# Three score banks used in turn, one bank shared by fillers and attention values, and a new order inside the step

**Profiler page.** One profiled execution on the slowest core, in us unless ns is written; L12 is line 12 of the kernel. 1 busy time (PEld: TensorE's weight loads), 2 busy tenths in 40 slices (PEclk: granted clock), 3 DMA queues, 4 the chain that ended last, 5 costly groups with the idle time before them and its releaser, 6 DMA issues.

```text
span 1933.1 us, 58651 instructions
## 1 busy us (share of the span) xinstructions
PE 1756.7 (91%) x18680; PEld 1333.7 (69%) x18680; DVE 1401.0 (72%) x5605; ACT 1335.6 (69%) x4530; POOL 930.2 (48%) x1933
## 2 busy tenths in 40 slices
PE   3999999999999999999999999999999999999985
PEld 3677677667776767776776767667667777777764
DVE  5778776677887667877766887767778777766654
ACT  2667776666777766777666777666777766678762
POOL 2444555444555444555544455444455545444432
PEclk8999999999999999999999999999999999999997
DMA  6000100000010010010010020010010000000000
GB/s 169 34 2 2 47 2 2 19 33 2 2 47 2 2 50 2 2 47 2 2 49 2 2 47 2 2 50 2 2 39 10 2 9 9 2 2 2 2 1 11
DMA packets 52978, 34.67 MB, mean 18 GB/s; under 512 B 21552, under 2 KB 50096, under 8 KB 51888
## 3 DMA queue, kind: packets, MB, share of 16 engines
q1 hardware_dynamic: 52656, 30.64, 6.1%
HBM read 30.11 MB, written 0.52 MB: 16 GB/s over the span
## 4 chain that ended last, share of the span: by engine, by line
PE 61%; DVE 17%; ACT 12%; issue 9%; POOL 1%; DVEq 1%; DMA 0%; SPq 0%; ACTq 0%; POOLq 0%
PE scores L498 18%; PE att L559 13%; ACT probs L754 11%; DVE scores L874 7%; PE q_ps L523 7%; PE turned L538 5%; PE proj L602 5%; DVE min_u L874 4%; PE out_ps L578 3%; PE proj L631 2%; DVE v L939 2%; PE proj L626 2%; PE proj L593 1%; PE proj L606 1%; PE proj L611 1%
## 5 line engine op out<-in xcount | busy, mean ns | idle before, releaser
L1134 POOL TENSOR_SCALAR probs<-probs,row_inv 128x256 f32<-128x256 f32 x1536 | 723.0, 488 | 911.6 <-DVE row_inv L884 911.6
L754 ACT ACTIVATE probs<-scores,min_u 128x256 f32<-128x256 f32 x1536 | 705.3, 475 | 37.3 <-DVE min_u L874 15.2
L773 ACT ACTIVATE q_hi<-q_ps 128x256 fp32r<-128x256 f32 (+1 forms) x384 | 188.3, 490 | 424.5 <-PE q_ps L523 424.5
L874 DVE CUSTOM_DVE_ANT_0 scores<-scores,neg_self 128x256 f32<-128x256 f32 x768 | 303.3, 456 | 229.1 <-PE scores L498 220.4
L874 DVE CUSTOM_DVE_ANT_0 scores<-scores,neg_cross 128x256 f32<-128x256 f32 x768 | 302.9, 456 | 180.2 <-PE scores L498 179.3
L754 ACT ACTIVATION_READ_ACCUMULATOR probs<-scores,min_u 128x1 f32 x1536 | 318.7, 207 | 0.0
L538 PE MATMUL turned<-ident,probs 64*128 64x64 f32 x6144 | 277.3, 230 | 1.0 <-issue 1.0
L889 DVE COPY probsT<-turned 128x512 f32<-128x512 f32 x384 | 257.0, 669 | 2.4 <-PE turned L538 2.4
L538 PEld LDWEIGHTS turned<-ident,probs 64*128 64x128 f32 x6144 | 224.0, 139 | 48.3 <-issue 2.0
L762 ACT ACTIVATE probsT<-turned 128x512 f32<-128x512 f32 x384 | 235.0, 612 | 1.4 <-PE turned L538 1.4
L895 DVE TENSOR_TENSOR q_lo<-q_ps,q_hi 128x256 fp32r<-128x256 f32 (+1 forms) x384 | 210.6, 548 | 9.0 <-ACT q_hi L773 9.0
(11 more groups left out here) (189 smaller groups left out, 3324.9 us busy)
## 6 DMA issues: line engine op xcount, KB each, us to landing
w_qkv<-in_sa_kv SPq DMA_DIRECT2D x6, 1024.0 KB, 7.6
w_qkv<-in_sa_q SPq DMA_DIRECT2D x6, 512.0 KB, 4.0
w_o<-in_sa_ow SPq DMA_DIRECT2D x6, 512.0 KB, 4.1
cw<-in_ca_qT SPq DMA_DIRECT2D x6, 512.0 KB, 6.4
cw<-in_ca_ow SPq DMA_DIRECT2D x6, 512.0 KB, 7.5
cw<-in_ca_kvT SPq DMA_DIRECT2D x24, 128.0 KB, 4.3
w_up<-in_ff_w SPq DMA_DIRECT2D x6, 256.0 KB, 3.0
w_down<-in_ff_w SPq DMA_DIRECT2D x6, 256.0 KB, 3.7
```

The lines of the kernel that those rows point to most:

```text
L754: e = nc.scalar.activation(probs[:, slot, r, :], scores[:, j, r, :], ACT.Exp, bias=min_u[:, slot, r:r + 1], scale=-1.0, accum_out=row_sum[ ...
L773: nc.scalar.activation(q_hi[:, s % 4, 0:n, :], q_ps[:, 0:n, :], ACT.Copy).then_inc(q_hi_taken, 1)
L874: d = nc.vector.tensor_tensor_reduce(out=scores[:, j, r, :], in0=scores[:, j, r, :], in1=neg_cross[:, b, :] if cross else neg_self[:, b, r ...
L1134: g = nc.gpsimd.tensor_scalar(probs[:, slot, r, :], probs[:, slot, r, :], row_inv[:, slot, r:r + 1], 1.0, ALU.mult, ALU.mult)
```

**Timings so far.**

| what | value |
|---|---|
| time, median of 3 (range) | 1936.99 us (1936.95 to 1938.97) |
| profiled execution, its span | 1934.87 us, 1933.1 us |
| busy: TensorE, its weight loads | 1756.7 us (91%), 1333.7 us (69%) |
| busy: VectorE, ScalarE, GpSimd | 1401.0 us (72%), 1335.6 us (69%), 930.2 us (48%) |
| granted TensorE clock, mean | 0.985 |
| scores of self pairs, first and last start | 17.0 and 1702.7 us |
| scores of cross pairs, first and last start | 192.6 and 1845.6 us |
| one cross step without a filler, scores to next scores | 1171.81 to 1175.87 us, 0.42 us of it idle |
| one self step with a value filler | 1001.63 to 1006.93 us, 0.42 us of it idle |

**Task.**

```python
def mha(s, t, kv_w, q_w, o_w, o_b, mask):              # H = 16 heads of D = 64
    k, v = split(s @ kv_w)
    q = t @ q_w
    scores = einsum('bhqd,bhkd->bhqk', q, k) * D ** -0.5
    scores = where(mask == 0, -1e9, scores)
    o = einsum('bhqk,bhkd->bhqd', softmax(scores), v)
    return o.reshape(b, s, H * D) @ o_w + o_b

def layer(t):                                          # 6 layers
    tn = ln(t, norm_g, norm_b); t = mha(tn, tn, *self_weights, tgt_mask) + t
    tn = ln(t, norm_g, norm_b); t = mha(src, tn, *cross_weights, src_mask) + t
    tn = ln(t, pre_g, pre_b);   t = t + relu(tn @ w1 + b1) @ w2 + b2
```

**Change tried.** A third bank holds scores: heads take the three banks in turn, and the first matmul of a pair waits for one exponential fewer, except in the first pair of a layer. The bank comes from att, which now is the same bank as proj; the filler waits for the attention values to be taken out, and the values wait for the filler to be taken out. On TensorE the filler moves ahead of the turn. On ScalarE the filler's copy moves between the two heads' exponentials and the queries' copy behind them. On VectorE the filler of the same step is taken right after the shifts, the attention sums are added after the first inversion, and the queries' second half is taken behind the turned copy, the second inversion and the norm's moments. On GpSimd the split of a norm moves ahead of the scaling. Cut to its core:

```diff
...
 SPLIT_V = 27
 SPLIT_QK = {34 + 3 * i: i for i in range(PAIRS)}
 SPLIT_UP = 22
+SCORE_BANKS = 3
+
+
+def score_bank(s, j):
+
+    return (2 * (s % STEPS) + j) % SCORE_BANKS
+
+
+def heads_of_others(s):
+
+    return 0 if s % STEPS == 0 else 1
 class Segment:
...
         self.turns_before, self.folds_before = turns_before, folds_before
         self.residual_at = {} if plan is WARM else {
-            **OUTS, **{s + 1: f for s, f in plan.items() if f[0] in RESIDUAL}}
+            **OUTS, **{s: f for s, f in plan.items() if f[0] in RESIDUAL}}
         self.residual = [self.residual_at[s] for s in sorted(self.residual_at)]
         self.normed = [f for f in self.residual if plan is not LAST or f[0] != "mlp_down"]
...
         e_aT = part(qkv_flat, B * RT * S, B, S)
-        scores = ctx.enter_context(nc.psum_tensor("scores", [P, 2, RT, S], F32))
+        scores = ctx.enter_context(nc.psum_tensor("scores", [P, SCORE_BANKS, RT, S], F32))
         turned = ctx.enter_context(nc.psum_tensor("turned", [P, 2, RT, S], F32))
-        att = ctx.enter_context(nc.psum_tensor("att", [P, 512], F32))
+        proj = ctx.enter_context(nc.psum_tensor("proj", [P, 512], F32))
+        att = proj
         out_ps = ctx.enter_context(nc.psum_tensor("out_ps", [P, 512], F32))
         q_ps = ctx.enter_context(nc.psum_tensor("q_ps", [P, 2, S], F32))
-        proj = ctx.enter_context(nc.psum_tensor("proj", [P, 512], F32))
         halves = lambda a: a.rearrange("p (a b) -> p a b", a=RT)
         turned_half = lambda h: turned[:, h].rearrange("p a b -> p (a b)").rearrange(
             "p (j k r q) -> p j k r q", j=2, k=RT, r=RT)
...
                 cross, b = layer_s >= SELF, layer_s % SELF // PAIRS
                 pe.wait_ge(q_taken, seg.pair(s) + 1)
-                wait(pe, exp_done, seg.pair(s) * 2)
+                wait(pe, exp_done, seg.pair(s) * 2 - heads_of_others(s))
                 for r in range(RT):
                     rows_at = slice(r * P, (r + 1) * P)
                     for i, (q, hi) in enumerate(((q_hi, True), (q_lo, True), (q_hi, False))):
...
                                 keys = (src_hi if hi else src_lo)[half, b, :]
                             else:
                                 keys = (q_hi if hi else q_lo)[half, s % 4, 1, :]
-                            mm = nc.tensor.matmul(scores[:, j, r, :], q[half, s % 4, 0, rows_at], keys,
+                            mm = nc.tensor.matmul(scores[:, score_bank(s, j), r, :], q[half, s % 4, 0, rows_at], keys,
                                                   start=(i == 0), stop=(i == 2))
                             if r == RT - 1 and i == 2:
                                 mm.then_inc(scores_ready, 1)
...
                     pe.wait_ge(taken, seg.pair(s) + 1)
                 wait(pe, att_taken, seg.pair(s))
+                wait(pe, proj_taken, seg.taken(seg.plan.values(), s + 2))
                 if not cross and c % (PAIRS // 2) == 0:
                     half = c // (PAIRS // 2)
...
                 if c == PAIRS - 1:
                     mm.then_inc(out_ready, 1)
-            def filler(seg, f, weights, bank=None):
+            def filler(seg, f, weights, bank=None, atts=0):
                 kind, b, c = f
                 if bank is None:
                     bank = proj[:, :]
                     wait(pe, proj_taken, seg.filler(f))
+                    wait(pe, att_taken, atts)
                 if kind in ("norm_self", "norm_cross", "norm_mlp"):
                     pe.wait_ge(z_ready, weights)
...
                         queries(seg, s + LEAD)
                     if not (final and s > STEPS + 1) and not (seg.plan is WARM and s < STEPS + 2):
                         output(seg, s - 2)
+                    if s in seg.plan:
+                        filler(seg, seg.plan[s], weights_of(seg, s, seg.plan[s]), atts=values_before(seg, s, final))
                     if not (final and s >= STEPS):
                         pair_turn(seg, s, 0)
                         pair_turn(seg, s, 1)
-                    if s in seg.plan:
-                        filler(seg, seg.plan[s], weights_of(seg, s, seg.plan[s]))
                     if not (final and s > STEPS) and not (seg.plan is WARM and s == STEPS):
                         pair_values(seg, s - 1)
                     for e in behind(s) if final else []:
...
                     if s > seg.steps[0] and not (final and s > STEPS + 1) and not (seg.plan is WARM and s == STEPS + 1):
                         take_att(seg, s - 2)
                     heads = not (final and s >= STEPS - 1)
+                    f = seg.plan.get(s, ("",))
+                    if heads:
+                        exps(seg, s + 1, 0)
+                    if f[0] and f[0] not in RESIDUAL + ("v",):
+                        take(seg.filler(f), f, seg.layer, turns=seg.turn(f) if f[0].startswith("norm") else 0)
+                    if heads:
+                        exps(seg, s + 1, 1)
                     if not (final and s >= STEPS - LEAD):
                         take_q(seg, s + LEAD)
-                    if heads:
-                        exps(seg, s + 1, 0)
-                        exps(seg, s + 1, 1)
                     if not (final and s >= STEPS):
                         take_turned(seg, s)
-                    if s in seg.plan and seg.plan[s][0] not in RESIDUAL + ("v",):
-                        take(seg.filler(seg.plan[s]), seg.plan[s], seg.layer)
                     for e in behind(s) if final else []:
                         stage(*e)
                 if not final:
...
                     turns = not (final and s >= STEPS)
                     if heads:
                         shift(seg, s + 1, 0)
+                    filled, f = seg.plan.get(s, ("",)), seg.residual_at.get(s)
+                    if heads:
                         shift(seg, s + 1, 1)
-
-                    before = seg.plan.get(s - 1, ("",))
-                    if before[0] in SPLIT:
-                        split_fold(seg.fold(before), before)
-                    if before[0] == "v":
-                        take_v(seg.filler(before), before)
-                    f = seg.residual_at.get(s - 1)
-                    if s == CUT:
-
-                        normalise(B - 1, seg.norms_before - 1)
-                    elif f in seg.normed:
-                        normalise(f[1], seg.norm_of(f))
-                    f = seg.residual_at.get(s)
-                    if f:
+                    if filled[0] == "v":
+                        take_v(seg.filler(filled), filled)
+                    elif filled[0] in SPLIT:
+                        split_fold(seg.fold(filled), filled)
+                    elif filled[0] == "mlp_down":
                         summed = add(seg, f)
-
-                    normed = f in seg.normed
-                    if not (final and s >= STEPS - LEAD):
-                        take_q(seg, s + LEAD)
+                    before = seg.residual_at.get(s - 1)
+                    if before in seg.normed:
+                        normalise(before[1], seg.norm_of(before))
                     if heads:
                         invert(seg, s + 1, 0)
+                    if f and f[0] != "mlp_down":
+                        summed = add(seg, f)
                     if turns:
                         take_turned(seg, s)
+                    if heads:
+                        invert(seg, s + 1, 1)
+                    normed = f in seg.normed
                     if normed:
                         dve.wait_ge(*summed)
                         moments(f[1])
+                    if not (final and s >= STEPS - LEAD):
+                        take_q(seg, s + LEAD)
                     if normed:
                         aggregate(f[1], seg.norm_of(f))
-                    if heads:
-                        invert(seg, s + 1, 1)
-                    if normed:
                         add_eps(f[1], seg.norm_of(f))
                     if seg.plan is PLAN and s - SPLIT_V in range(4):
                         split_v(s - SPLIT_V, seg.layer + 1)
...
                     if s + 1 in seg.residual_at:
                         add_bias(seg, seg.residual_at[s + 1])
                     f = seg.residual_at.get(s)
+                    if seg.plan.get(s, ("",))[0].startswith("norm"):
+                        split_tn(seg.filler(seg.plan[s]), seg.plan[s][1], seg.turn(seg.plan[s]))
                     if not (final and s >= STEPS - 1):
                         scale_probs(seg, s + 1, 0)
-                    if not (final and s >= STEPS - 1):
                         scale_probs(seg, s + 1, 1)
                     if f in seg.normed:
                         root(f[1], seg.norm_of(f))
-                    if seg.plan.get(s, ("",))[0].startswith("norm"):
-                        split_tn(seg.filler(seg.plan[s]), seg.plan[s][1], seg.turn(seg.plan[s]))
                     if seg.plan is WARM and s in WARM_NORMS:
                         root(WARM_NORMS[s], WARM_NORMS[s])
```

(18 more changed lines are left out.)

**Predicted.** TensorE was taken to bound the kernel, with 93 us of waits as the ceiling. Removing 70 us and charging 38 us for a longer q loop left a gain of 32 us: 1905 us, 8 times in 10 between 1850 and 1955.

**After the run.** Slower: a run takes 0.67% more time than it did.

The changed kernel takes 1950.31 us (median of 4, 1948.91 to 1952.0) against 1936.97 us before, measured beside it. The ratio is 1.0067 with an interval of 1.0049 to 1.0084: slower by 0.67%, 13 us, where 32 us less had been forecast. The loss is small but clear of the spread. The time lies inside the forecast's range of 1850 to 1955 us, on the side of a loss.

What follows compares the result with a forecast made beforehand.

Steps and rivals of the forecast that it cites:

- the new wait between filler and values: On TensorE, attention values wait for the filler's bank: 0.65 us of turns as cover against a copy of about 0.7 us plus handover.
- TensorE's waits can be removed, 70 us of 93: Idle TensorE time over the 1830 us in which pairs run: a 93 us ceiling, 70 us of it counted as removed.
- the three kinds of wait that the prediction named: On TensorE, middle 1200 us: scores waiting for exponentials, 33.8 us; filler waiting for VectorE's copy of the previous value filler, 14.2 and 12.8.
- the loop through the two copies of q: Later q copies on ScalarE and VectorE lengthen the step's loop: estimated 3.8 us against 3.65 of TensorE work, cross step without filler.
- The charge of 6.5 us a layer: Cost set for the longer q loop, with weight splits of about 1 us, fourteen a layer, also in it: 38 us in all.
- The strongest way to the other side: The q loop with splits, norms and bias additions, not TensorE, sets most steps: about 1990 us; slower overall was given 0.25.

**Why the prediction was wrong.**

The forecast was 1905 us, a gain of 32 us; the kernel took 1950.3 us, a loss of 13. The main cause: the attention values now share a bank with the filler, and for 20 to 24 fillers in a layer the copy that empties the bank stands in ScalarE's list between the two heads' exponentials. From 400 to 1600 us TensorE's values wait 49.0 us for such copies. With the copies of the norms and of the MLP's first product moved to VectorE, right behind the shifts, the kernel took 1910.6 us instead of 1950.3; with ScalarE's filler copy moved one head's exponentials further back, and nothing else changed, it took 2073.2 us.

- **That the new wait between filler and values is nearly covered, by 0.65 us of turns against a copy of 0.7 us,** is the step that failed. It holds for the value fillers, which VectorE copies right behind its shifts: the values wait 1.0 us for them from 400 to 1600 us. It was applied to all fillers, and the sum had no term of its own for those that ScalarE copies; all the waits that were to remain had 23 us in it (93 less 70). There the copy does not start when the filler ends but when the first head's exponentials end. In one cross step of the changed kernel the filler ends at 554.38 us, the copy runs from 554.99 to 555.83, and the turns that were to cover it end at 555.02; TensorE then waits 0.86 us. The missing term measures 40 us by the move to VectorE, and 20.6 us of such waits are left from 400 to 1600 us after it.
- **That TensorE's waits can be removed, 70 us of 93,** was right. Of the three kinds of wait that the prediction named, 60.8 us from 400 to 1600 us, 1.0 us is left. They went for two reasons: the scores' 33.8 us with the third bank, the fillers' 27.0 us with the new order, since with the banks of before under the new order no such wait of a filler is left either. With both new costs taken out, by the copies on VectorE and the copies of q in their old places, the kernel takes 1878.7 us, 58 us under the old one.
- **That the loop through the two copies of q (q_hi on ScalarE, q_lo on VectorE) grows, by 38 us in all,** was right in kind and nearly in size: with the copies of q put back ahead of the exponentials and ahead of the first inversion, the changed kernel falls by 30 us to 1920.3 us, and the 32.0 us in which queries wait for q_lo from 400 to 1600 us are gone. The charge of 6.5 us a layer was not added up from the loop lengths beside it, so that it came so near is in part luck.
- **The strongest way to the other side** was named as this loop setting most steps, at about 1990 us. The kernel did get slower, but the loop costs about 30 us, and by itself it would have left a gain: with the filler copies on VectorE and the loop left as it is, 1910.6 us against 1937.3.
- **The two costs add.** With both repairs the kernel takes 1878.7 us, against 1880.6 us from the two alone. Most of what looked like a price of the shared bank is a price of where the copy stands: the bank is still shared in that kernel.
- **The exchange of banks** is nearly a draw under the new order: with two score banks and a separate bank for the values the kernel takes 1942.4 us, 8 us less than the changed one. The scores' waits for exponentials come back there, with 74.3 us from 400 to 1600 us.

Why the values must wait for the filler's copy at all: they are written to the first 256 columns of the bank, where every filler lies too, and would overwrite it. A norm's transposes leave the other 256 columns free. The Trainium skill, "PSUM — Partial Sum Buffer", section "PSUM bank collisions raise a hardware error", says that two engines may not touch one bank in the same partitions at once, even at different columns, and that PSUM should be guarded by bank rather than by address. So by the skill the values would have to wait in other columns as well; no run here tried it.

Open: how much of the loss in single steps comes from the weight splits on VectorE that now stand between q_lo and the first shift (qk_hi and qk_lo, 552.19 to 553.26 us in the cross step above). No run moved them alone. No run had both repairs with the banks of before, or the copies on VectorE in the kernel before, so it is not shown how much of the 58 us is the third bank's. GpSimd's new order was not undone alone either; TensorE waits 0.8 us for its scaling from 400 to 1600 us.

**What to carry to other kernels.**

When two users are put into one PSUM bank, price the wait for each user that empties it, by the place of its copy in its engine's list: the time runs from the end of what stands ahead of the copy, where that is later than the end of the matmul that filled the bank. Here the copy that frees the shared bank was better placed where it could start as the matmul ended, even on the busier engine (VectorE, 75% busy, was 40 us better than ScalarE, 68%). When an edit holds several reorderings, group step lengths by kind of step in the two traces: here that told the winning steps from the losing ones, and two repairs then split a net of +13 us into two losses of 30 and 40 us and a gain of 58.

**What was not expected of the hardware.**

VectorE's busy time rose from 1401.0 to 1456.0 us with the same 5605 instructions, and the records of its main instructions hardly changed (shift 456 and 456 ns, turned copy 669 and 679, q_lo 548 and 553). All their durations add to 1865 us before and 1870 us after. Records of back-to-back instructions overlap: shifts that last 0.46 us start 0.38 us apart, and busy time counts an overlap once. The overlaps add to 464 us before and 414 us after, where VectorE stood idle ahead of 1409 instructions instead of 964. So busy time rose here by 55 us with hardly more work, and should not be read as load.

ScalarE was not short of time and still the wrong place. The Trainium skill, "Perfetto Trace Analysis", section "Optimizing Scalar/DVE Operations", says that offloading some work to Scalar may make sense if DVE (VectorE) is saturated. VectorE, 75% busy, was not, and here moving work the other way, onto it, brought 40 us.
